# Attention and FP4 feed-forward on eight cores: constants, centring, weights' power and x1 moved between queues and engines

### What is the reference?

```python
n = layernorm(x)                       # per token; q = n, k = v = ctx
# 8 heads of 16, S = 64: mLSTM, parallel and stabilised
ig, fg = [n, ctx, ctx] @ igate_kernel + b_i, [n, ctx, ctx] @ fgate_kernel + b_f
cs = cumsum(log_sigmoid(fg));  log_D = cs[s] - cs[t] + ig[t]  (t <= s, else -inf)
m = max_t(log_D);  C = (q k^T / 4) * exp(log_D - m)
h = (C / (max(|sum_t C|, exp(-m)) + 1e-6)) v
x1 = x + head_layernorm(h) * outnorm_weight
# feed-forward; fp4() rounds blocks of 16 to the grid 0, .5, 1, 1.5, 2, 3, 4, 6 times max|block|/6
y = fp4(layernorm(x1))
out = x1 + fp4(silu(y @ fp4(w_gate).T) * (y @ fp4(w_up).T)) @ fp4(w_down).T
```

### What does the change do?

Four things, and beside them many statements become steps of the order lists without another place.

1. The constant block loses the two masks and the outnorm weight (which moves into the block of `centre`). VectorE makes the masks from the identity.
2. TensorE centres v wholly behind the gates' turn. The low parts of the rows are read by ScalarE from `av` and `mx` (with a negated mask), the high part of the row from `nd` and not `n1`; `n1` is made last.
3. `magic_w` (the power of two added to the squared weights) goes from VectorE to ScalarE.
4. x1 of pairs 2 and 3 goes from VectorE to GpSimd, ahead of `x_grid` 0 and 1.

```diff
-for name, width in (("ident", P), ("head", H2), ("a4", A4), ("gk", 3 * G2), ("bias", G2), ("wn", E)):
+for name, width in (("ident", P), ("gk", 3 * G2), ("bias", G2)):
...
-            sp.dma_start(cmat[:], centre).then_inc(s_centre, 16)
+            sp.dma_start(cw[:], centre).then_inc(s_centre, 16)
...
-            pool.wait_ge(s_row1hi, A4)
+            def m_step(_):
+                pool.wait_ge(s_n1, 1)
                 g.tensor_tensor(res[:], n0[0:S], n1[0:S], ALU.add).then_inc(s_res, 1)
...
                     (w_grid, 1), (weigh_heads, 1), (w_quant, 1), (residual, 1), (w_grid, 2), (w_quant, 2),
-                    (x_grid, 0), (x_quant, 0), (x_grid, 1), (x_quant, 1), ...
+                    (weigh_heads, 2), (residual, 2), (x_grid, 0), (x_quant, 0),
+                    (weigh_heads, 3), (residual, 3), (x_grid, 1), (x_quant, 1), ...
...
-                act.wait_ge(s_pack, 16)
+                act.wait_ge(s_masks, 1)
                 a.activation(kTm[:, :, h2, :], ..., ACT.Copy, scale=head_mask[:, h2:h2 + 1])
...
+            def row1_low(j):
+                act.wait_ge(s_masks, 3)
+                act.wait_ge(s_mx, 1)
+                a.activation(row1[0:S, j], mx[0:S]..., ACT.Copy, scale=a4_minus[0:S, j:j + 1])
...
+            def magic_w(c):
+                r = blocks_of(c)
+                act.wait_ge(s_wsq, c + 1)
+                a.activation(ww[:, r], wsq[:, r], ACT.Copy, bias=OFF * MAGIC).then_inc(s_ww, 1)
...
-                    (exp_d, 0), (exp_d, 1), (exp_m, 0), (exp_d, 2), (copy_em, 0), (square_w, 0), (exp_d, 3),
-                    (square_w, 1), (square_w, 2), (squares, 0), ...
+                    (exp_d, 0), (exp_d, 1), (exp_m, 0), (exp_d, 2), (copy_em, 0), (square_w, 0), (magic_w, 0), (exp_d, 3),
+                    (square_w, 1), (magic_w, 1), (square_w, 2), (magic_w, 2), (squares, 0), ...
...
+            def make_masks(_):
+                dve.wait_ge(s_pack, 16)
+                v.tensor_reduce(head_mask, ident.rearrange("p (a h d) -> p h a d", h=H2, d=DH), AX.XY, ALU.max)
+            def make_masks4(_):
+                v.tensor_reduce(a4_mask, ident.rearrange("p (x a t) -> p a x t", a=A4, t=T), AX.XY, ALU.max)
+                dve.wait_ge(s_masks, 2)
+                v.tensor_scalar(a4_minus, a4_mask, -1.0, None, ALU.mult)
...
-                    (c_product, 0), (w_inverse, 1), (w_inverse, 2), (c_product, 1), (c_product, 2), (magic_w, 0),
-                    (c_product, 3), (magic_w, 1), (normaliser, 0), (magic_w, 2), (normaliser_done, 0),
+                    (c_product, 0), (w_inverse, 1), (w_inverse, 2), (c_product, 1), (c_product, 2),
+                    (c_product, 3), (normaliser, 0), (normaliser_done, 0),
...
-                    (c_product, 7), (x_round, 0), (scale_heads, 2), (ln2_mean, 1), (weigh_heads_late, 2),
-                    (normaliser, 3), (residual_late, 2), (normaliser_done, 3), ...
+                    (c_product, 7), (x_round, 0), (scale_heads, 2), (ln2_mean, 1),
+                    (normaliser, 3), (normaliser_done, 3), ...
-                    (x_inverse, 1), (weigh_heads_late, 3), (x_scale, 1), (residual_late, 3), (ln2_apply, 4),
+                    (x_inverse, 1), (x_scale, 1), (ln2_apply, 4),
...
-            gates_q(range(0, T))
-            centre_v(0)
-            te.transpose(GT[:, 0:P], rows[:, P:2 * P], ident)
-            te.transpose(GT[:, P:2 * P], rows[:, 0:P], ident).then_inc(s_gtr, 1)
-            centre_v(1)
+                    (gates_q, 7), (turn_gates, 0), (centre_v, 0), ... (centre_v, 7), (logits, 0), ...
```

More of the change, by code:

```diff
@@ L77, in xattn_ffn @@
         ctx_T = sb("ctx_T", [P, TOK])
-        cmat = sb("cmat", [P, P])
+        cw = sb("cw", [P, 2 * P])
+        masks = sb("masks", [P, H2 + 2 * A4])
         pk = sb("pk", [P, PACK])
@@ L84, in xattn_ffn @@
         drop = sb("drop", [P, 2, S])
-        ident, head_mask, a4_mask = pk[:, PK["ident"]], pk[:, PK["head"]], pk[:, PK["a4"]]
-        wn_row, gate_bias = pk[:, PK["wn"]], pk[:, PK["bias"]]
+        ident, gate_bias = pk[:, PK["ident"]], pk[:, PK["bias"]]
+        cmat, wn_row = cw[:, 0:P], cw[:, P:2 * P]
+        head_mask, a4_mask = masks[:, 0:H2], masks[:, H2:H2 + A4]
+        a4_minus = masks[:, H2 + A4:H2 + 2 * A4]
         gk = pk[:, PK["gk"]].rearrange("p (c g) -> p c g", c=3)
@@ L194, in xattn_ffn @@
         s_x = [sem(f"x_loaded{i}") for i in range(2)]
+        s_masks = sem("masks_made")
         s_pack, s_c16 = sem("pack_loaded"), sem("bf16_constants_loaded")
@@ L308, in _, with sum_kernels, pad_h, m_after @@
             g.memset(drop[:, :, 0:1], -3e38).then_inc(s_scanc, 1)
-            pool.wait_ge(s_pack, 16)
-            g.tensor_tensor(wkv[:], gk[:, 1, :], gk[:, 2, :], ALU.add).then_inc(s_gw, 1)
-            for i in range(RING):
+            def sum_kernels(_):
+                pool.wait_ge(s_pack, 16)
+                g.tensor_tensor(wkv[:], gk[:, 1, :], gk[:, 2, :], ALU.add).then_inc(s_gw, 1)
+            def pad_h(i):
                 g.memset(hq[i][:, I:IP], 0.0).then_inc(s_hpad, 1)
-            pool.wait_ge(s_row1hi, A4)
[L316 to L320, removed]
+            def m_step(_):
+                pool.wait_ge(s_n1, 1)
+                g.tensor_tensor(res[:], n0[0:S], n1[0:S], ALU.add).then_inc(s_res, 1)
+            def m_after(_):
+                pool.wait_ge(s_res, 1)
+                g.tensor_tensor(res_c[:], cs[0:S], res[:], ALU.subtract).then_inc(s_res, 1)
+            def m_bound(_):
+                pool.wait_ge(s_res, 2)
+                g.tensor_scalar(res[:], res_c[:], -EXP_TOP, None, ALU.max).then_inc(s_res, 1)
             def w_scale(c):
@@ L393, in _ @@
             for step, index in (
+                    (sum_kernels, 0), (pad_h, 0), (pad_h, 1), (pad_h, 2), (pad_h, 3),
+                    (m_step, 0), (m_after, 0), (m_bound, 0),
                     (w_scale, 0), (w_scale, 1), (w_scale, 2), (w_rows, 0), (w_rows, 1), (w_rows, 2), (w_round, 0),
@@ L407, in _, with ln1_log, ln1_rstd, copy_qT @@
             a.preload_act_table_set("natural_log_exp_and_others")
-            act.wait_ge(s_small, 2)
-            for r in range(2):
+            def ln1_log(r):
                 q4 = slice(4 * r, 4 * r + 4)
+                act.wait_ge(s_small, 2)
                 act.wait_ge(s_mv1, 4 * r + 4)
                 a.activation(lnv1[:, q4], mv1[:, q4, 1], ACT.Ln, bias=small[:, 0:1]).then_inc(s_ln1, 1)
+            def ln1_rstd(r):
+                q4 = slice(4 * r, 4 * r + 4)
                 act.wait_ge(s_ln1, r + 1)
                 a.activation(rstd1[:, q4], lnv1[:, q4], ACT.Exp, scale=-0.5).then_inc(s_rstd1, 1)
+            def copy_qT(r):
+                act.wait_ge(s_qtr, r + 1)
+                a.activation(qT[:, r * 512:(r + 1) * 512], QT[r][:], ACT.Copy).then_inc(s_qev, 1)
             def mask_k(h2):
@@ L431, in _ @@
[L431 to L443, removed]
-                act.wait_ge(s_vc, half + 1)
[L445 to L464, removed]
+            def abs_f(_):
+                act.wait_ge(s_gtr, 1)
+                a.activation(fab[:], GT[:, 0:P], ACT.Abs).then_inc(s_fab, 1)
+            def exp_f(_):
+                act.wait_ge(s_fab, 1)
+                a.activation(eg[:], fab[:], ACT.Exp, scale=-1.0).then_inc(s_eg, 1)
@@ new lines, in log_f, with place_v @@
+            def log_f(_):
+                act.wait_ge(s_eg, 1)
+                a.activation(lg[:], eg[:], ACT.Ln, bias=1.0).then_inc(s_lg, 1)
+            def place_v(i):
+                half, h2 = divmod(i, 2)
+                rows = slice(S * h2, S * h2 + S)
+                act.wait_ge(s_vz, 1)
+                act.wait_ge(s_vc, half + 1)
+                a.activation(vbd[rows, half * BC * A4 // 2:(half + 1) * BC * A4 // 2, h2, 0:DH],
+                             VC[half][rows, :].rearrange("p (g d) -> p g d", d=DH), ACT.Copy).then_inc(s_vbd, 1)
@@ new lines, in place_a @@
+            def place_a(i):
+                part, h2 = divmod(i, 2)
+                rows = slice(S * part + 32 * h2, S * part + 32 * h2 + 32)
+                act.wait_ge(s_c16, 16)
+                act.wait_ge((s_a, s_p1)[part], 1)
+                a.activation(a01[rows].rearrange("p (b h s) -> p b h s", b=2, h=H2)[:, :, h2, :],
+                             (av, p1)[part][rows].rearrange("p (b s) -> p b s", s=S), ACT.Copy).then_inc(s_ap, 1)
+            def row1_low(j):
+                act.wait_ge(s_masks, 3)
+                act.wait_ge(s_mx, 1)
+                a.activation(row1[0:S, j], mx[0:S].rearrange("p (b s) -> p b s", s=S), ACT.Copy,
+                             scale=a4_minus[0:S, j:j + 1]).then_inc(s_row1lo, 1)
@@ L569, in _ @@
             for step, index in (
-                    (exp_d, 0), (exp_d, 1), (exp_m, 0), (exp_d, 2), (copy_em, 0), (square_w, 0), (exp_d, 3),
-                    (square_w, 1), (square_w, 2), (squares, 0), (square_norm, 0), (head_log, 0), (head_scale, 0),
```

(165 more changed lines are left out.)

60 lines of the change are left out of this document (12 added, 48 removed).

### What did one profiled run look like?

The page is one execution under the profiler, slowest core; times in us unless marked ns, Lnnn a source line. Parts: engine busy times, 40 slices in busy tenths (PEclk is TensorE's granted clock), DMA queues, the critical chain, the costliest instruction groups (busy, mean ns, idle before and its releaser), DMA issues.

```text
span 72.7 us, 1549 instructions; the slowest of 8 cores (71.2 to 72.7 us)
## 1 busy us (share of the span) xinstructions
PE 60.8 (84%) x492; PEld 42.1 (58%) x492; DVE 58.4 (80%) x196; ACT 45.8 (63%) x121; POOL 37.2 (51%) x60
## 2 busy tenths in 40 slices
PE   4990389999838999999999999974979989696970
PEld 1330299888535898877575444521535686575950
DVE  3789785639996976999999999899886999999200
ACT  5113309479958957741967559869485778787440
POOL 7950200000088989999870007275844977975000
DMA  0979997100000000000000000000000001002031
GB/s 7 275 78 205 327 348 265 53 9 0 5 0 0 0 9 0 0 0 0 5 0 9 0 0 0 0 0 0 0 9 0 0 0 43 29 0 77 5 102 42
DMA packets 1880, 3.45 MB, mean 47 GB/s; under 512 B 208, under 2 KB 1104, under 8 KB 1872
## 3 DMA queue, kind: packets, MB, share of 16 engines
q1 hardware_dynamic: 1872, 3.35, 16.2%
HBM read 2.83 MB, written 0.52 MB: 46 GB/s over the span
## 4 chain that ended last, share of the span: by engine, by line
DVE 32%; PE 24%; ACT 10%; issue 10%; DMA 10%; POOL 8%; SPq 2%; POOLq 1%; DVEq 0%
DMA ctx_T<-ctxT 10%; PE ps L953 5%; DVE ps L800 3%; PE ps L1069 3%; DVE ps L805 3%; DVE ps L822 3%; PE ps L924 3%; PE ps L905 3%; DVE C L704 3%; DVE st L749 3%; POOL wall L338 2%; PE ps L913 2%; DVE hs L828 2%; PE ps L1042 2%; DVE ww L852 2%
## 5 line engine op out<-in xcount | busy, mean ns | idle before, releaser
L382 POOL TENSOR_TENSOR hg<-hs,hw 128x352 bf16<-128x352 f32 x7 | 6.5, 930 | 3.8 <-DVE hs L828 3.8
L1069 PE MATMUL ps<-wdT,hqT 128*128 128x128 f32 x48 | 7.4, 288 | 1.0 <-ACT hqT L544 0.9
L953 PE MATMUL ps<-qbd,kTm 128*128 128x256 f32 x32 | 7.9, 386 | 0.0
L1069 PEld LDWEIGHTS ps<-wdT,hqT 128*128 128x128 f32 x48 | 6.0, 191 | 3.2 <-ACT hqT L544 3.2
L1028 PE MATMUL ps<-wT,xqT 128*128 128x352 f32 x16 | 6.5, 495 | 1.0 <-ACT xqT L518 0.5
L368 POOL TENSOR_TENSOR xg<-xs,xw 128x256 bf16<-128x256 f32 x4 | 2.9, 726 | 8.3 <-DVE xs L790 8.3
L1042 PE MATMUL ps<-wT,xqT 128*128 128x352 f32 x16 | 6.1, 464 | 0.7 <-DVE hs L828 0.7
L316 POOL TENSOR_TENSOR res<-n 64x128 f32<-64x128 bf16 x1 | 0.4, 418 | 12.0 <-DVE row L680 12.0
L953 PEld LDWEIGHTS ps<-qbd,kTm 128*128 128x128 f32 x32 | 5.7, 190 | 0.7
L390 POOL TENSOR_TENSOR hq<-hg,hsz 128x352 f32<-128x352 bf16 x7 | 5.5, 793 | 0.5
L704 DVE SCALAR_TENSOR_TENSOR C<-ps,D 128x512 f32<-128x512 f32 x8 | 5.3, 674 | 0.6 <-ACT D L470 0.6
(11 more groups left out here) (130 smaller groups left out, 168.4 us busy)
## 6 DMA issues: line engine op xcount, KB each, us to landing
cb<-c SPq DMA_DIRECT2D x1, 904.0 KB, 9.2
wall<-wts SPq DMA_DIRECT2D x1, 576.0 KB, 10.2
x_all<-x SPq DMA_DIRECT2D x2, 256.0 KB, 3.2
ctx_T<-ctxT SPq DMA_DIRECT2D x2, 256.0 KB, 7.1
out<-out_sb SPq DMA_DIRECT2D x3, 128.0 KB, 2.2
pk<-pack SPq DMA_DIRECT2D x1, 195.0 KB, 5.8
out<-out_sb SPq DMA_DIRECT2D x2, 64.0 KB, 1.6
cmat<-centre SPq DMA_DIRECT2D x1, 64.0 KB, 6.9
```

The source lines that it names most:

```text
L382: g.tensor_tensor(hg[t % RING][:, cut], hs[t % RING][:, cut], hw[t % RING][:, cut], ALU.subtract).then_inc(s_hg, 1)
L953: mm = te.matmul(LG[t][:, b2 * 256:(b2 + 1) * 256], kTm[:, b].rearrange("p h s -> p (h s)"), qbd[:, b].rearrange("p a s -> p (a s)"), star ...
L1069: mm = te.matmul(DN[t], hqT[t % RING][:, c, :], wdT[:, c, :], start=(c == 0), stop=(i == T and c == 2))
```

### What were the times without the change?

| | |
|---|---|
| time, median of 3 runs | 74.51 us (74.05 to 76.44) |
| the profiled execution | 74.51 us, span 72.7 us (cores 71.2 to 72.7) |
| busy: PE, VectorE, ScalarE, GpSimd | 60.8, 58.4, 45.8, 37.2 us |
| chain of waits: VectorE, PE, ScalarE, DMA, GpSimd | 32%, 24%, 10%, 10%, 8% |
| constant block `pk`, `ctx_T`, issue to landing | 5.8 us, 7.1 us |

### What was expected?

The prediction took two in-order queues as the bound: ScalarE up to the first log_d product, then a VectorE, GpSimd and ScalarE loop from 36 to 47 us. 1.3 - 0.3 = +1.0 us on 74.51 gave about 75.5 us, range 73.5 to 76.8.

### Faster or slower?

The edit cost 4.9% of the run time.

The kernel after takes 77.86 us (median of 4 runs, 77.31 to 78.25) against 74.5 us before: ratio 1.049, 95% interval 1.040 to 1.058, slower by about 3.4 us. It lies above the forecast range of 73.5 to 76.8. Medians are of all executions, while the ratios leave out those in the slower state that some executions of every kernel fall into, so the two can differ by some tenths of a per cent.

A forecast was written before the change was run, and what follows sets the result against it.

The forecast's parts named there:

- +1.3 us in the middle: GpSimd's x grid of pair 0 slips 1.7 us, so pair 3's head log and statistics, and the tail, slip 1.3 us.
- -0.3 us in front: Up to the first log_d product: about 0.5 us gained, 0.3 us kept after the weights' additions on ScalarE.
- the sum: Middle and front together: 1.3 - 0.3 = +1.0 us on 74.51, about 75.5 us.
- and not 0.5: Front: the gates' turn starts 0.6 to 0.8 us earlier, so log_d should start about 0.5 us earlier.
- fit into waits: Masks made on VectorE cost it about half a microsecond, mostly in waits that it has anyway.
- take back part of the gain: Weights' additions on ScalarE, ahead of D of tile 3 and pair 0's squares, take back most of the front's gain.
- The named way to the other side: Front's gain survives, VectorE makes att of pairs 2 and 3 earlier, GpSimd never blocks: about 73.3 us; faster by over 2%: 0.1.

### Why was the prediction wrong?

The forecast was 75.5 us, from 74.5 by +1.3 us in the middle and -0.3 us in front, range 73.5 to 76.8. Measured: 77.86 us, ratio 1.049 (1.040 to 1.058).

The main cause is the move of x1 of pairs 2 and 3 to GpSimd. With it undone alone the kernel took 75.03 us, and made alone in the kernel before it took that from 74.5 to 77.07 us, of which a stop of VectorE told of below is about 0.4. It acts in two ways: it delays the queues by 1.3 to 1.5 us on every core, and it halves TensorE's clock for a while on some, which costs those another 1.2 us.

The first was forecast and had the right size. GpSimd did x1 of pair 2 before the x grid of pair 0, ScalarE's copy of the turned x waited for that, and the head log of pair 3 waited behind the copy. I put it at 1.3 us. In the traces the stretch from `att` of pair 2 to the statistics of pair 3 grew from 5.69 us to 6.97 with x1 moved alone and to 7.15 with the whole change. On core 0 the log slipped by 1.2 us, and the rest came where I had put nothing: x1 of pair 3 took 0.3 us longer on GpSimd, from `att` to the statistics 2.07 and not 1.78 us. With the log put ahead of the copy on ScalarE, and idle matmuls in TensorE's gap, it was 5.80 us and the kernel took 74.72 us, with x1 still on GpSimd. That one reordering was worth 1.5 us (76.18 to 74.72), a part of which can be the clock, as it also shortened a later gap of TensorE from 1.88 to 0.51 us. The Trainium skill says the same of the engines, "TensorE: Matmul & The Clock Gate", section "Architectural detail: the array is 16× 32×32, not 1× 128×128": the queues of ScalarE and VectorE are strictly first in, first out. By that rule the trace agrees: ScalarE had the log's input at 39.42 and did it at 40.82, behind the copy and a weights' copy.

The step that failed is the sum, 1.3 us in the middle less 0.3 us in front. It ends where the delay reaches the statistics, with no term for what the wait does to TensorE, and its term for the front had the wrong sign. First the missing term. The same late x grid left TensorE idle for 2.04 us before it turned x of pair 0. In four of eight cores of the profiled execution the granted clock then fell, on core 0 from 1.00 to 0.59 and 0.56 in the stretches of 40 to 44 us, that is for most of them at 1.2 and not 2.4 GHz. Its gate and up steps, of two products each, started 1.18 us apart and not 0.59. The 14 idle matmuls that follow in TensorE's list, which are there to keep the engine running, then began late, and the turn of x of pair 1 came 8.2 us behind that of pair 0, and 6.84 us on the cores that kept their clock. With 8 of the 14 moved into the idle stretch no core fell there, that distance was 6.84 us on all cores, and the time was 76.18 us: filling the hole was worth 1.7 us of the 77.86. From the statistics to the end the cores with this fall alone took 31.9 and 32.0 us and not 30.7: 1.2 us. The slowest core took 32.9, since its clock fell a second time at about 54 us. The Trainium skill, same page, section "What's actually happening", says the clock has these two states, by how busy the engine has been; the two distances, 1.18 and 0.59 us, agree. The trace of before held the warning: between GpSimd's x grid of pair 0 (36.51 us) and the log (39.75) stands the turn of x on TensorE (38.05), with idle matmuls in its list on both sides, and a slip of 1.7 us on the input of that turn must make a hole in TensorE about as long.

Then the front. It was forecast to keep a gain of 0.3 us, and at `att` of pair 2 it stood 0.5 us later (medians of the eight cores, 35.6 and 35.1 us). Up to the first C nothing was gained: the medians are 21.3 us before and after. Three things account for it.

- From the gates' sum to the first C it took 8.72 us (13.24 to 21.96 on the slowest core) and not 9.02 (13.57 to 22.59 before). That is a gain of 0.3 us, and not 0.5, since the low rows of the running maximum on ScalarE now end last (first log_d product 20.01, its third part 20.69).
- The masks did not fit into waits. On cores whose context arrives in time VectorE has no wait there, and on four cores the gates' sum came 0.5 to 0.6 us earlier with the masks loaded (on one 5.81 and not 6.30 us from the first normalised q).
- My rows were those of the slowest core, core 4, which waited for its context until 9.14 us. In six of the others the gates' sum stood at 11.99 to 12.55 and not at 13.57, so the waits in which I placed the masks were largely not there.

Behind the first C the weights' additions on ScalarE were forecast to take back part of the gain. From C of tile 0 to `att` of pair 0 the stretch grew from 5.9 to 6.5 us. With x1 already back on VectorE, returning the additions too shortened it by 0.3 to 0.4 us, and the time went from 75.03 to 74.36 us, with overlapping intervals. Of these 0.67 us 0.3 to 0.4 are a stop of VectorE at about 48.5 us for nothing that the profile shows, which was there with the additions still on ScalarE and gone with them returned. Masks, centring, additions and this stop together cost 0.5 us by the medians (75.03 against 74.5), 0.9 by the ratio of 1.012.

So 0.5 us in front, 1.5 us in the queues and 1.2 us for the early fall make 3.2 of the 3.4 us measured; this sum is an estimate from one execution of each kernel.

The named way to the other side, att so much earlier that GpSimd never blocks, did not occur: `att` of pair 2 came at 35.3 to 36.6 us in all cores, before at 34.8 to 36.3.

Open are two things. One is that stop. It stood on all eight cores at the same product with x1 alone back and with everything back and the masks loaded, where it cancelled the half microsecond that loading them gave (74.72 us with it). With x1 alone moved it stood two such products later. The other four variants and the kernel before do not have it, and what brings it was not tried. The other is a second fall of the clock, at about 52 to 57 us in the kernel after and at 50 to 54 us on three cores with x1 back and on two with x1 and additions back. It need not be the change's own: 34 of 152 cores in 19 executions of the kernel before had a mean clock under 0.98, and 19 of 80 with the masks loaded, though neither profiled execution shows a fall. Where in those executions the clock fell is not recorded, and what starts the late fall was not tried.

### What carries over to other kernels?

When a step moves to another engine, follow not only the chain that ends at it but every in-order list that holds a consumer of what is now delayed; the cheap cure is often there (the log and its scale put ahead of two copies on ScalarE gave about 1.5 us back), not at the moved step. Where a delay opens a hole in TensorE's list, add a term for the clock, and put the filler work ahead of the wait and not behind it; look for the next hole, too, if the filler is taken from there. And read the front of a multi-core kernel on a typical core as well as on the slowest, for there the wait may be the DMA's.

### What did the runs show of the hardware?

- An idle stretch of TensorE of about 2.0 us, between stretches at full clock, was followed by half clock in four of eight cores and not in the other four, in one execution with the same instructions (idle 2.04 us on core 0, which fell, and 2.03 us on core 1, which did not). In the kernel before with x1 moved alone it was one of eight, behind 1.81 us; the others had 1.78 to 1.81 us and did not fall.
- VectorE stopped for 0.41 us ahead of one instruction, waiting for nothing that the profile shows, on all eight cores of three variants. In two it was the same product (with x1 back at 48.5 us on core 0, with the masks loaded at 47.95), in the third, x1 moved alone, the product two tiles later (56.76).
- At half clock pairs of 128x352 f32 products started 1.18 us apart, at full clock 0.59 us; VectorE, ScalarE and GpSimd passes kept their lengths (`att` of pair 3 on VectorE 0.42 us on core 0, which had fallen, and on core 1, which had not; the GpSimd pass behind it 0.73 and 0.72 us).
